# A language-model tower on one core: 60 instead of 89 no-ops ahead of TensorE's first product

### Which function is being tuned?

```python
h = emb_table[x]                                     # [64, 128, 256]
for d in range(8):
    h = h + 0.1 * ((base @ W_exp[d].T) @ W_proj[d].T) * (domain == d)
z = layernorm(h)
q, k, v = z @ Wq.T + bq, z @ Wk.T + bk, z @ Wv.T + bv   # 16 heads of 16
h = h + softmax(q / (4 * exp(beta)) @ k.T + bias) @ v @ Wo.T + bo
z = layernorm(h)
h = h + (z @ We + be) * max(softmax(z @ Wg + bg))
```

### What was edited?

The loop ahead of TensorE's first step emits 60 no-ops instead of 89. TensorE's stream is otherwise the same, instruction by instruction, and so are the streams of the other engines. TensorE's code comes in blocks of 256 instructions; every instruction behind the no-ops now stands 29 places earlier in the stream.

```diff
-            for _ in range(89):
+            for _ in range(60):
                 pe.nop(hint="fill", nofuse=True)
```

### What did one profiled run look like?

How to read it: one execution, slowest core, us unless ns; L and a number is a source line. 1 busy time by engine, 2 the same in 40 slices (tenths; PEclk the granted TensorE clock), 3 DMA queues, 4 the chain that set the end, 5 groups by cost and what they waited for, 6 DMA issues and landing times.

```text
span 529.9 us, 26902 instructions
## 1 busy us (share of the span) xinstructions
PE 493.9 (93%) x11850; PEld 469.3 (89%) x11850; DVE 416.0 (78%) x889; ACT 333.2 (63%) x650; POOL 335.9 (63%) x488
## 2 busy tenths in 40 slices
PE   2889988999999999999999999999999999988883
PEld 1789988999999999999999999999999999887772
DVE  2868757788888888888888888888888888866683
ACT  4355655666776676766677667676667667755341
POOL 5675775576677766676667766666766666544340
PEclk9989989999999999999999999999999999988797
DMA  7010110001111111111111111110111000000011
GB/s 208 21 40 25 32 34 2 24 22 44 43 44 42 35 32 43 43 29 38 43 43 43 43 33 33 44 43 25 42 43 43 23 25 24 24 22 24 23 41 60
DMA packets 14647, 20.50 MB, mean 39 GB/s; under 512 B 2372, under 2 KB 12486, under 8 KB 14534
## 3 DMA queue, kind: packets, MB, share of 16 engines
q1 hardware_dynamic: 11462, 10.36, 5.8%
q0 software_dynamic: 3072, 8.43, 5.8%
HBM read 10.39 MB, written 8.39 MB: 35 GB/s over the span
## 4 chain that ended last, share of the span: by engine, by line
PE 89%; DVE 3%; issue 3%; ACT 1%; POOL 1%; DMA 1%; DVEq 0%; POOLq 0%
PE ps L910 35%; PE ps L897 26%; PE ps L882 9%; PE ps L1019 9%; PE ps L1003 8%; PE ps L994 2%; PE ps L931 1%; DMA row<-table,id_sb 1%; POOL row L302 1%; DVE ln_raw L689 0%; ACT xn L454 0%; DVE base_lo L665 0%; ACT k_slots L503 0%; DMA id_sb<-ids 0%; DVE xn_lo L677 0%
## 5 line engine op out<-in xcount | busy, mean ns | idle before, releaser
L340 POOL TENSOR_TENSOR expert_lo<-expert_t,expert_hi 128x512 fp32r<-128x512 f32 x32 | 41.4, 1293 | 85.8 <-ACT expert_hi L489 85.8
L364 POOL TENSOR_TENSOR attention<-probs,prob_inv 128x1024 f32<-128x1024 f32 x32 | 61.3, 1917 | 35.1 <-DVE prob_inv L753 35.1
L503 ACT ACTIVATE k_slots<-ps,k_bias,const_sb 128x256 f32<-128x256 f32 x128 | 61.8, 563 | 26.5 <-PE ps L897 26.5
L302 POOL DMA_INDIRECT row<-table,id_sb x64 | 64.8, 1013 | 17.4 <-issue 14.7
L454 ACT ACTIVATE xn<-h,ln_shift,ln_rstd 128x256 f32<-128x256 f32 x128 | 69.3, 593 | 1.2 <-POOL ln_shift L334 0.9
L748 DVE TENSOR_REDUCE prob_sum<-probs 128x32 f32<-128x1024 f32 x32 | 39.0, 1220 | 20.7 <-ACT probs L523 20.5
L1019 PE MATMUL ps<-probs_t,v_sb 32*32 32x64 f32 x4096 | 48.2, 226 | 7.4 <-issue 4.2
L1019 PEld LDWEIGHTS ps<-probs_t,v_sb 32*32 32x32 f32 x4096 | 41.2, 103 | 13.5 <-issue 7.2
L466 ACT ACTIVATE xn_hi<-ps 128x512 fp32r<-128x512 f32 x32 | 19.2, 598 | 53.7 <-PE ps L882 53.7
L1003 PE MATMUL ps<-k_slots,q_t 32*32 32x64 f32 x4096 | 50.5, 224 | 1.9 <-issue 1.8
L735 DVE TENSOR_REDUCE score_max<-ps 128x32 f32<-128x1024 f32 x32 | 39.2, 1224 | 16.4 <-PE ps L1003 16.4
(11 more groups left out here) (124 smaller groups left out, 1815.5 us busy)
## 6 DMA issues: line engine op xcount, KB each, us to landing
out<-out_sb SPq DMA_DIRECT2D x32, 256.0 KB, 2.2
row<-table,id_sb POOLq DMA_INDIRECT x64, 2.9
out_sb<-w_proj SPq DMA_DIRECT2D x1, 256.0 KB, 2.8
out_sb<-w_exp SPq DMA_DIRECT2D x1, 256.0 KB, 3.0
h<-wo SPq DMA_DIRECT2D x1, 256.0 KB, 3.3
wf_sb<-we SPq DMA_DIRECT2D x1, 256.0 KB, 3.4
h<-wq SPq DMA_DIRECT2D x1, 256.0 KB, 4.1
h<-wk SPq DMA_DIRECT2D x1, 256.0 KB, 4.4
```

What stands on the lines that cost most here:

```text
L302: pool.indirect_dma_start(row[c.quad][:, t, :], None, table, bass.IndirectOffsetOnAxis(id_sb[:, 2 * c.k + t:2 * c.k + t + 1], 0))\
L340: pool.tensor_tensor(expert_lo[c.par][:, :, :], expert_t[c.par][:, :, :], expert_hi[c.par][:, :, :].bitcast(FP32), ALU.subtract)\
L364: pool.tensor_tensor(attention[c.par][:, :, :], probs[c.par][:, :, :], prob_inv[c.par][:, :].unsqueeze(2).to_broadcast([128, 32, BLOCK]), ...
L503: last = act.activation(k_slots[c.par][:, a, s, :], ps_k[:, a, :], ACT.Identity, scale=in_slot[:, s:s + 1], bias=k_bias[:, s, a:a + 1])
```

### How fast was the old version?

| | |
|---|---|
| median of 3 runs | 533.97 us (532.54 to 534.96) |
| profiled execution, its own time | 531.73 us |
| its span | 529.9 us |
| PE busy | 493.9 us (93%), 11850 matmuls and as many weight loads |
| DVE, ACT, POOL busy | 416.0, 333.2, 335.9 us |
| chain that ended last | PE 89%, DVE 3%, issue 3% |
| instruction queue q8, whole run | 96 packets, 1.57 MB |
| instruction queue q8, 235 to 265 us | 6 packets, 0.10 MB |
| mean granted TensorE clock | 0.972 |

### Faster or slower?

The kernel now needs 1.4% more time.

With 60 no-ops the kernel takes 539.50 us (median of 4 runs, 538.81 to 540.28), beside 533.25 us for the kernel before (4 runs): a ratio of 1.0141, interval 1.01 to 1.0183. It is slower by 6.3 us. The quotient of the two medians is 1.0117, inside that interval. Further down, ratios leave out executions that fell into a slower state, and medians and ranges do not. The profiled execution has a span of 537.5 us, 7.6 us more than that of before.

A forecast was written before the change was run, and what follows sets the result against it. TensorE was taken to bound the kernel from about 95 to 430 us. From 533.97 us, minus 0.7 (steady stretch) plus 0.5 (fill and drain) gave 533.8 us, range 529.5 to 538.5.

The forecast's parts named there:

- Fill and drain: Start and end of the kernel, where fewer products per step shift the crossings: plus 0.5 us, within plus or minus 3.
- the no-ops themselves cost nothing: Ahead of TensorE's first product: the no-ops run while it waits for its first gathered rows, so term 0.
- The places of the crossings: Per chunk, from matmul 21 to 35 of L1019, fourth expert matmul to the transposes behind, 65 to 80 of L1003.
- the shortest block grows: Steady stretch: the shortest of three blocks grows from about 3.1 to 4.4 us, ending rare stalls, minus 0.5 to 1 us.
- the steady term: Steady stretch, about 95 to 430 us: rare stalls at block crossings go, entered in the sum as minus 0.7 us.
- a stall of 0.31 us in the weight loads of the expert product: After the third expert matmul (L897), TensorE stood 0.31 us for issue only; the three crossings were placed from it.
- The way to the other side: New crossings stall in each steady chunk: 25 at 0.31 us, 8 us, 541.7 us; slower by over 0.5% had chance 0.24.
- the last long stall of the drain: Last of three drain stalls inside the short matmuls of L1003 and L1019: may lengthen by 1 to 1.7 us.

### Why was the prediction wrong?

The forecast was 533.8 us with a range of 529.5 to 538.5 us; the kernel took 539.50 us, beside 533.25 us for the one before.

**The main cause.** TensorE's instructions come in blocks of 256, three to a chunk. With 60 no-ops one of the three crossings falls behind the 79th of the 128 short score matmuls of each chunk, and there the next block is not yet usable. The 21 steady chunks compared took 320.56 us, where they took 310.48 us with 89 no-ops. The stops at this very place, 0.27 to 0.83 us in every chunk, add up to 11.5 us, beside 0.7 us with 89; the rest of these chunks became 0.7 us shorter. Fill and drain gave 2.5 us back.

**That the no-ops themselves cost nothing** was right for 60 and 89: in both kernels TensorE's first product waits for gathered rows, to 9.24 and 9.96 us. It holds only up to a number: with 316 no-ops the first product started at 24.22 us, at most 0.077 us each. With these 316, one whole block more than 60, every crossing stood where it stands with 60, and the same stops behind the 79th matmul came back.

**The places of the crossings** were right. The one in the scores was put at about the 65th matmul before and the 80th after; the stops stand behind the 65th and the 79th. The other two stopped nothing in the steady stretch of the changed kernel.

**The step that failed is "the shortest block grows, so the rare stalls of the steady stretch should go: minus 0.5 to 1 us".** It took the time between two crossings as the time that a fetch has. The shortest block, ahead of the crossing in the expert product, did grow, and the one stop there (0.38 us) went. But the block ahead of the crossing in the scores shrank, from 5.7 to 4.5 us by the forecast's own estimate, and was held to be long enough. The traces show that its fetch begins late in the block, so that of these 4.5 us only 2.08 us count, where there were 2.38 us with 89 no-ops. The fetch itself took 0.88 to 1.43 us (median 1.26, with 89 no-ops 0.96), and TensorE went on 1.2 to 1.6 us after its end: more than 2.08 us together in every chunk. So the steady term was +10.1 us instead of -0.7. The crossings were placed from a stall of 0.31 us in the weight loads of the expert product, read as a rare loss to be won back; the trace of before also has stops at the crossing in the scores, 0.46 us in the chunk at 333 us and 0.18 us in the one at 126 us, which the forecast did not read, and they were the sign of how near the edge that crossing was.

**The way to the other side that the forecast named** was what happened: new crossings that stall in each steady chunk, 25 at 0.31 us, 541.7 us. It was off in the size (0.48 us a chunk over 21 chunks, at one of three crossings). Slower by over 0.5% had been given a chance of 0.24.

**Fill and drain** were taken as +0.5 us within 3; they gave -1.6 and -0.9 us. That the last long stall of the drain would grow was right in its sign and not in its size: it went from 1.89 to 2.12 us, by 0.23 and not by 1 to 1.7 us. The one before it went from 1.05 to 1.98, but a stop of 1.06 us in the scores ahead of them went.

**The other places that were tried** bear this out. With 104 no-ops the crossing in the scores was harmless, but another fell into the output product some 1.5 us after its fetch began, and held the next matmul back by 0.66 to 1.50 us in each chunk: 551.17 us. With 30 no-ops the crossing moved on to the 94th score matmul, it came 2.18 us after the fetch began, and the kernel took 534.27 us, as fast as before (ratio 1.0006, 0.9971 to 1.004). Its one trace was of its slowest execution and has stops much like those with 60, with fetches of 1.28 us in the median. Where the fetch began at its usual place and took 0.94 and 0.99 us the stop was 0.11 and 0.14 us, and with 60 no-ops such fetches cost 0.27 us; shorter fetches in its quicker executions would explain its lower median, but no trace of them shows it. With 29 no-ops put back at the start of the steady steps, behind the 60, the crossing was again behind the 65th matmul, and the kernel took 536.60 us (ratio 1.0039, 1.0 to 1.0079). Moving four no-ops from ahead of the scores to behind them, to make the fetch begin earlier, did not move the fetch: 537.15 us, a ratio of 1.0099, beside 539.25 us and 1.0100 for 60 no-ops on the same chip.

The Trainium skill (Runtime: NRT & Kernel Launch, Instruction fetch mechanics) says that the sequencer fetches the next page while it executes the current one. The traces agree, with the fetch beginning 1.15 us (60 no-ops) and 1.59 us (89) ahead of the masks of a chunk, in the median; they add that with 60 no-ops this is too late by 0.27 us and more.

### What carries over to other kernels?

A kernel whose steady loop is a whole number of instruction blocks meets its crossings at the same places in each round, so a shift of some instructions far away can add a stop to every round. Look for idle time put down to issue that returns with the same count of instructions left. Take the time from the instruction fetch to the crossing, and not the length of the block, and look at how long the fetch itself took. A stream that stalls there once in a while is at the edge: of the shifts tried here (30, 60, 104 and 316 no-ops for 89) none was faster, and three were slower.

### What did the runs show of the hardware?

- After a stop at a crossing TensorE went on 1.2 to 1.6 us after the end of the q8 packet, in the scores and in the output product alike. Crossings reached less than 1.32 us after that end stopped it.
- The q8 packet of 16.4 KB ahead of the scores took 0.88 to 1.61 us in the five traces of the table. The stops of one kernel lie about 0.27 us apart.
- Executions of one kernel differ: the kernel before ranged from 530.54 to 538.75 us on one chip, the one with 30 no-ops from 531.67 to 538.16 us.
- A no-op on TensorE cost between 0.056 and 0.077 us at the head of the stream, where 128 short context matmuls with their weight loads took 1.48 us, 0.0116 us a pair.
